# An AdaLN mixture-of-experts layer on one core: expert weights loaded without a wait, and closing sums split between TensorE and VectorE

**Profiler page.** The page is one execution under the profiler, slowest core; times in us unless marked ns, Lnnn a source line. Parts: engine busy times, 40 slices in busy tenths (PEclk is TensorE's granted clock), DMA queues, the critical chain, the costliest instruction groups (busy, mean ns, idle before and its releaser), DMA issues.

```text
span 613.7 us, 10642 instructions
## 1 busy us (share of the span) xinstructions
PE 555.6 (91%) x3060; PEld 305.1 (50%) x3061; DVE 365.5 (60%) x875; ACT 260.0 (42%) x527; POOL 230.7 (38%) x298
## 2 busy tenths in 40 slices
PE   4989999999999999999998885898999999999950
PEld 3453233333433334234342465747988988975340
DVE  6386667677688775898765452423444444426961
ACT  3114546655766556564766213411433433440100
POOL 6100000000302823038227530675666666673633
PEclk9977999999999999999999997999999999999976
DMA  7242145100501314112033494424556455408800
GB/s 222 42 130 93 36 96 146 28 19 6 110 15 38 106 47 103 23 39 96 19 145 140 160 280 118 122 94 134 180 173 186 148 164 167 116 1 317 305 30 34
DMA packets 42352, 67.99 MB, mean 111 GB/s; under 512 B 9105, under 2 KB 32023, under 8 KB 41952
## 3 DMA queue, kind: packets, MB, share of 16 engines
q1 hardware_dynamic: 30216, 45.62, 26.7%
q0 software_dynamic: 7680, 17.67, 7.9%
q10 hardware_dynamic: 4416, 4.20, 2.1%
HBM read 38.93 MB, written 27.51 MB: 108 GB/s over the span
## 4 chain that ended last, share of the span: by engine, by line
PE 73%; DVE 9%; POOL 7%; DMA 4%; issue 4%; ACT 1%; SPq 1%; POOLq 0%; ACTq 0%; DVEq 0%
PE ps L935 21%; PE ps L948 9%; PE ps L1173 9%; PE ps L1208 6%; PE ps L884 5%; POOL dispatched L568 5%; PE ps L1158 3%; PE ps L906 3%; PE ps L1032 3%; PE ps L893 3%; DMA xe<-dispatched 3%; DVE max_q L1296 2%; PE ps L1026 2%; PE ps L961 2%; PE ps L870 2%
## 5 line engine op out<-in xcount | busy, mean ns | idle before, releaser
L1296 DVE TENSOR_REDUCE max_q<-ps 128x1 f32<-128x512 f32 x256 | 163.7, 685 | 74.7 <-PE ps L906 73.0
L754 ACT ACTIVATE probs<-ps 128x512 f32<-128x512 f32 x256 | 138.0, 596 | 100.8 <-PE ps L935 100.5
L583 POOL DMA_INDIRECT results<-y_sb,dest x96 | 93.6, 975 | 77.8 <-ACT y_sb L800 39.8
L906 PE MATMUL ps<-k_even,q_even 31*128 31x512 f32 x256 | 76.1, 715 | 1.1 <-DMA k_even<-qk_raw 1.1
L935 PE MATMUL ps<-q_even,k_even 32*128 32x512 f32 x256 | 76.2, 654 | 0.9 <-DVE max_q L1296 0.9
L906 PE MATMUL ps<-k_odd,q_odd 31*128 31x512 f32 x256 | 73.5, 639 | 0.0
L1173 PE MATMUL ps<-up_sb,oT 128*128 x384 | 71.6, 330 | 0.5 <-issue 0.5
L935 PE MATMUL ps<-q_odd,k_odd 32*128 32x512 f32 x256 | 71.3, 637 | 0.0
L1173 PEld LDWEIGHTS ps<-up_sb,oT 128*128 128x128 f32 x384 | 62.3, 193 | 1.1 <-issue 1.1
L541 POOL TENSOR_TENSOR rstd<-veps,mhalf 128x4 f32<-128x4 f32 x4 | 4.1, 1036 | 133.2 <-DVE veps L1378 129.6
L1208 PE MATMUL ps<-down_sb,e_hidT 96*128 x192 | 49.8, 382 | 4.5 <-ACT e_hidT L808 4.5
(11 more groups left out here) (208 smaller groups left out, 794.8 us busy)
## 6 DMA issues: line engine op xcount, KB each, us to landing
xe<-dispatched SPq DMA_DIRECT2D x96, 129.0 KB, 2.1
up_sb<-results SPq DMA_DIRECT2D x16, 512.0 KB, 5.7
up_sb<-in_up SPq DMA_DIRECT2D x2, 3072.0 KB, 10.8
dispatched<-pad_rows SPq DMA_DIRECT2D x33, 129.0 KB, 5.1
down_sb<-in_down SPq DMA_DIRECT2D x1, 3072.0 KB, 24.9
x<-in_x ACTq DMA_DIRECT2D x4, 512.0 KB, 4.8
out<-x ACTq DMA_DIRECT2D x16, 128.0 KB, 2.6
mod_b<-modulation SPq DMA_DIRECT2D x1, 1536.0 KB, 12.6
```

Of the source, the lines that this page charges most:

```text
L583: pool.indirect_dma_start(out=yk, out_offset=bass.IndirectOffsetOnAxis(ap=dest[:, n:n + 1], axis=0), in_=y_sb[:, n % (2 * YP), :], in_offs ...
L754: act.activation(probs[:, u % 8, :], ps[:, st_bank(t.b, g, u), :], ACT.Exp).then_inc(exp_done, 1)
L906: pe.matmul(ps[:, banks[u % len(banks)], :], q_rows[b % 2][32 * i:32 * i + ONE, g, qt * P:(qt + 1) * P], k_rows[b % 2][32 * i:32 * i + ONE ...
L1296: dve.tensor_reduce(max_q[:, g % 2, qt, i:i + 1], ps[:, banks[(16 * g + n) % len(banks)], :], AXX, ALU.max).then_inc(max_done, 1)
```

**Old kernel.**

| | us |
|---|---|
| median of three runs | 616.5 |
| the profiled execution | 615.47, span 613.7 |
| granted TensorE clock, 348 to 354, 372 to 378, 378 to 384 | 0.74, 0.50, 0.98 |
| TensorE busy from 366 to 372 | 0.13 of 6.00 |
| last GpSimd addition to x ends | 605.5 |
| busy in the span: PE, DVE, ACT, POOL | 555.6, 365.5, 260.0, 230.7 |

**Computes.**

```python
x = x + gate1 * attention(modulate(norm(x)))      # 16 heads of 16
h = modulate(norm(x))                             # per batch, shift and scale from c @ wmod
routing_weights = softmax(h @ gate_w.T)           # 32 experts, 4 kept per token
topk_w, topk_idx = top_k(routing_weights, 4)
topk_w = topk_w / sum(topk_w)
shared_out = (silu(h @ sg.T) * (h @ su.T)) @ sd.T # 512 hidden, every token
y = sigmoid(h @ shared_expert_gate.T) * shared_out
y += sum over the token's 4 experts of w_e * ((silu(gate) * up) @ dn_w.T)   # 96 hidden
out = x + gate2 * y
```

**Modification.** SyncE issues the rest of the expert weights as soon as the last attention product is done; the wait for the dispatch of batch 2 now stands behind them, ahead of the xe loads. In the finish section the turning of h_odd (HT), the logits and the order of VectorE's routing work each move one or two names later, and ranks and counts go behind pair 2. In the closing stage TensorE sums the four rows of every even tile (four products with the identity into PSUM bank 0 or 1), VectorE those of every odd tile with one reduction; VectorE multiplies both by the gate, and GpSimd only adds to x. Before, VectorE and GpSimd added in two steps, GpSimd one tile in four. The shared network there uses four banks instead of six, and is cut differently among the tiles.

```diff
-    BANKS = (4, 5, 7, 6, 2, 3)
+    BANKS = (4, 5, 7, 6)
...
-        cuts = {0: (0, 7), 1: (7, 8), 4: (8, 9), 5: (9, 10), 8: (10, 13), 9: (13, 14), 12: (14, 16), 14: (16, 18), NT: (18, 20)}
-        return self.shared[slice(*cuts.get(t, (0, 0)))]
+    def part(self, n):
+        cuts = (0, 9, 10, 13, 16, 18, 19, 20)
+        return self.shared[cuts[n]:cuts[n + 1]] if n + 1 < len(cuts) else []
...  SyncE
             sp.wait_ge(pv_done, 4 * NG * B)
-            for j in range(TJ):
-                sp.wait_ge(disp[j], 16 * (B - 1) * TOPK)
             sp.dma_start(up_sb[:, E * 2 * DM:2 * E * 2 * DM], up[P:2 * P, :]).then_inc(up_ld, 16)
             sp.dma_start(down_sb[:, :], down).then_inc(up_ld, 16)
...
             sp.wait_ge(tab_s, 1)
+            for j in range(TJ):
+                sp.wait_ge(disp[j], 16 * (B - 1) * TOPK)
             written(sp, fin, "SU3@0")
...
+                    sp.wait_ge(part_s if t % 2 else sum_full, (t - CR) // 2 + 1)
...  GpSimd: closing stage, its own sums left out
+                pool.wait_ge(prod_s, t + 1)
+                pool.tensor_tensor(x[:, t * D:(t + 1) * D], x[:, t * D:(t + 1) * D], y_sb[:, t % CR, :], ALU.add).then_inc(x3_done, 1)
...  ScalarE, finish: tanh_gate(0, 3) ahead of h2T_out
+                tanh_gate(0, 3)
                 for k in range(KD):
                     h2T_out(t, k)
-                tanh_gate(0, 3)
...  ScalarE, closing stage
+            for c in range(2):
+                tanh_gate(B - 1, c)
             for t in range(NT):
-                if t in (5, 8, 10):
-                    for c in {5: (0, 1), 8: (2,), 10: (3,)}[t]:
-                        tanh_gate(B - 1, c)
+                if t in (2, 4):
+                    tanh_gate(B - 1, 1 + t // 2)
...  TensorE, finish
-                    if name == "SU2@0":
+                    if name == "SU3@0":
                         pe.wait_ge(h2_norm, TJ * t.b)
                         for k in range(KD):
                             rows_to_columns(t, f"HT{k}", h2[(t.b - 1) % 2], k)
-                    if name == "SU3@0":
+                    if name == "SD0@0":
                         logits(t)
...  TensorE, first pairs
-                    if begun is None and r == 1:
+                    if begun is None and r == 2:
                         ranks(fin)
                         counts(fin)
...  TensorE, closing stage
-            for name in late.shared:
+            for name in late.part(0):
                 shared(name)
+            for n in range(NT // 2):
+                t = 2 * n
+                pe.wait_ge(comb_ld[t % CR], 16 * (t // CR) + 16)
+                if n >= 2:
+                    pe.wait_ge(prod_s, 2 * n - 3)
+                for k in range(TOPK):
+                    mm = pe.matmul(ps[:, n % 2, 0:D], ident[:, :], comb[:, t % CR, k * D:(k + 1) * D], start=(k == 0), stop=(k == TOPK - 1))
+                mm.then_inc(sum_full, 1)
+                for name in late.part(n + 1):
+                    shared(name)
...  VectorE, finish: SD0@0 ahead of the routing, SD1@0 behind it
-                    if name[1] != "D":
+                    if name != "SD1@0":
                         shared(name)
...
-                for c in range(2):
-                    shared(f"SD{c}@0")
+                shared("SD1@0")
...  VectorE, closing stage
+            for name in late.part(0):
+                shared(name)
+            for n in range(NT // 2):
+                odd = 2 * n + 1
+                dve.wait_ge(comb_ld[odd % CR], 16 * (odd // CR) + 16)
+                if n >= 2:
+                    dve.wait_ge(prod_s, 2 * n - 2)
+                dve.tensor_reduce(gtmp[:, n % 2, :], comb[:, odd % CR, :].rearrange("p (k d) -> p d k", k=TOPK), AXX, ALU.add).then_inc(part_s, 1)
+                dve.wait_ge(sum_full, n + 1)
+                gated_sum(2 * n, ps[:, n % 2, 0:D])
+                dve.wait_ge(part_s, n + 1)
+                gated_sum(odd, gtmp[:, n % 2, :])
+                for name in late.part(n + 1):
+                    if name[1] == "D":
+                        dve.wait_ge(prod_s, 2 * n + 2)
+                    shared(name)
```

More of the change, by code:

```diff
@@ L152, in __init__ @@
         for n, name in enumerate(self.shared):
-            self.take(name, self.BANKS[n % len(self.BANKS)], used)
-    def in_front_of(self, t):
-        cuts = {0: (0, 7), 1: (7, 8), 4: (8, 9), 5: (9, 10), 8: (10, 13), 9: (13, 14), 12: (14, 16), 14: (16, 18), NT: (18, 20)}
-        return self.shared[slice(*cuts.get(t, (0, 0)))]
+            self.take(name, self.BANKS[n % 4], used)
+    def part(self, n):
+        cuts = (0, 9, 10, 13, 16, 18, 19, 20)
+        return self.shared[cuts[n]:cuts[n + 1]] if n + 1 < len(cuts) else []
 def adaln_moe_kernel(nc, x_in, wq, wk, wv, wo, gate, up, down, sgate, sup, sdown, c_in, wmod_in, out):
@@ L289, in adaln_moe_kernel @@
         comb_ld = [sem(f"comb_ld{i}") for i in range(CR)]
-        part_s, prod_s, x3_done, stored, late_s = (sem(n) for n in ("part_s", "prod_s", "x3_done", "stored", "late_s"))
+        part_s, sum_full, prod_s, x3_done, stored, late_s = (sem(n) for n in ("part_s", "sum_full", "prod_s", "x3_done", "stored", "late_s"))
         passed = sem("passed")
@@ L347, in st_bank @@
             return ST[(16 * NG * b + 16 * g + n) % 3]
[L349 to L355, removed]
         def hidden_bank(q, r):
@@ L598, in _ @@
             for t in range(NT):
[L599 to L610, removed]
                 if t >= 2 * TJ:
                     pool.wait_ge(late_s, (t - 2 * TJ) // 2 + 1)
-                pool.tensor_tensor(x[:, t * D:(t + 1) * D], x[:, t * D:(t + 1) * D], add, ALU.add).then_inc(x3_done, 1)
+                pool.wait_ge(prod_s, t + 1)
+                pool.tensor_tensor(x[:, t * D:(t + 1) * D], x[:, t * D:(t + 1) * D], y_sb[:, t % CR, :], ALU.add).then_inc(x3_done, 1)
                 pool.wait_ge(x3_done, t + 1)
@@ L1726, in _, with gated_sum @@
             gated(PAIRS - 1, XP - 1)
-            def closing_sum(t):
+            def gated_sum(t, total):
                 b = t // TJ
[L1731 to L1734, removed]
                 if t >= CR:
                     dve.wait_ge(x3_done, t - CR + 1)
-                dve.tensor_tensor(y_sb[:, t % CR, :], four[:, 0:D], mod_b[:, (3 * b + 2) * D:(3 * b + 3) * D], ALU.mult).then_inc(prod_s, 1)
-            for t in range(NT):
-                for name in late.in_front_of(t):
+                dve.tensor_tensor(y_sb[:, t % CR, :], total, mod_b[:, (3 * b + 2) * D:(3 * b + 3) * D], ALU.mult).then_inc(prod_s, 1)
+            for name in late.part(0):
[13 more added lines that the diff above has]
+                        dve.wait_ge(prod_s, 2 * n + 2)
                     shared(name)
[L1742 to L1745, removed]
 def kernel(**inputs):
```

**Effect.** Slower: a run takes 1.2% more time than it did.

The changed kernel takes 624.0 us (median of four runs, 623.18 to 624.64) against 616.64 us for the kernel before beside it: ratio 1.0119, interval 1.0096 to 1.0142, some 7.4 us. The profiled execution took 622.35 us, with a span of 620.6 us, 6.9 us more than before. Of these 6.9 us, 4.5 had arisen when the closing stage began (its first shared product starts at 550.76 us, before at 546.23), and 2.4 arose in it.

The account below looks back on a forecast made before the run. The prediction took the middle stretch (late weights delaying the expert pairs) and the closing stage (VectorE setting the pace) to bound the end: 616.5 - 9 - 2 = 605.5 us, range 599.5 to 611.

Parts of the forecast that it names:

- some 3 us late: Middle stretch: batch 2's dispatch scatters, sharing the DMA engines with the earlier weights, may end this much late.
- 9 us of gain forecast for the middle: Middle stretch: without SyncE's wait, the expert pairs start at 365 us instead of 374.15.
- strongest rival: Weights slow the chained scatters, cancelling their gain; slow reductions add 3 us in the closing stage: 619 us; slower side 0.05.
- the slower side: Whole kernel: the outcome slower by over 0.2%, given chance 0.05.
- The warmer clock that was forecast: Middle stretch: a warmer TensorE clock gives perhaps 1 us; ranks one pair later cost about as much.
- A gain of 2 us was forecast: Closing stage: VectorE sets the pace at 3.1 us a pair; last addition ends near 603.3 us instead of 605.5.
- 49 us of work: Closing stage: TensorE's estimated work from 546.2 us, including half the four-way sums, claimed not to limit.

**Why the prediction was wrong.**

**The outcome.** A gain of 11 us was forecast, to 605.5 us, and a loss of 7.4 was measured. The main cause: GpSimd scatters the rows of batch 2 to DRAM, and six megabytes of expert weights, issued 13 us earlier, now move at the same time. The scatters took up to 21.0 us to land instead of at most 4.5. Each waits for the one four before it, so GpSimd, which starts the second normalisation of batch 3 when the last has landed, did so at 363.68 us instead of 348.18, 15.5 us late. Everything from there to the first expert pair follows it. With the wait ahead of the weights put back alone, the kernel took 619.47 us, ratio 1.0042 to the kernel before instead of 1.0119: 4.7 of the 7.4 us. The traces put some 2.4 us of the rest in the closing stage.

**What held.** The reading of the kernel before was right: the weights were issued late, TensorE stood 8 us idle for the xe loads behind them, and issued at 334.65 us the weights landed near 360.6, where 361 to 363 was forecast. The first pair no longer waited for xe.

**The step that failed.** The forecast let the scatters of batch 2 share the DMA engines with the weights and end "some 3 us late". That term was mis-sized: it was 15.5 us. These 12.5 us make most of the 13.7 us between the 9 us of gain forecast for the middle and the 4.7 us by which the pairs started late. The prediction named this mechanism as its strongest rival, at 619 us, where it costs only as much as the early weights gain, and gave the slower side only 0.05; the trace of the kernel before showed the scatters with the DMA engines three quarters free (share 0.25), and nothing about how they fare beside another queue.

**Why the scatters suffered so much.** It goes with the size of the other queue's packets. In the window from 336 to 346 us of the changed kernel the weights' queue moved 146 packets with 3.33 MB, 23 KB each, while a scattered row is 1 KB. With the same bytes as packets of 8 KB, issued within 3.8 us, no scatter took more than 8.0 us and the kernel took 616.2 us; as packets of 2 KB none took more than 7.2 us and it took 614.53 us, ratio 0.9951 (0.9923 to 0.9979). The Trainium skill, page "DMA: Bandwidth & Descriptors", section "Queues, rings and completion order", says that a DMA engine goes round its queues by whole packets and drains one before it switches; these runs agree, since the delay shrinks with the packet at equal traffic, but they don't show the turns themselves. Smaller packets also came as more loads (7 loads with 8 KB and 28 with 2 KB, instead of 2), and no run separates the two. The delay doesn't vanish: even with 2 KB the last scatter took 7 us, and why 2 KB is hardly better than 8 was not taken apart.

**The new order of the finish section.** It was forecast to let TensorE work on instead of waiting 2.79 us for h_odd. With the scatters in time it does: with the wait put back, TensorE no longer waits for h_odd, but then it waits 11.12 us for xe, and the pairs start at 373.82 us as they did at 374.15. With late scatters the traces show 4.2 us for it: with the early weights alone, in the old order, TensorE waits 18.82 us for h_odd instead of 15.11, and the pairs start 19.4 us after GpSimd goes on instead of 15.2. But 15 us of waiting is more than the shared work kept ahead of it can fill. The warmer clock that was forecast did come at the pairs, whose first turning took 1.04 us instead of 2.08. But the granted clock had been down to 0.50, 1.2 GHz, in the wait ahead, so eight products of the shared network took 4.63 us instead of 3.70.

**The closing stage.** A gain of 2 us was forecast, with VectorE at 3.1 us a pair of tiles as the limit and TensorE, with 49 us of work, not limiting. (A reduction of 2.1 us and two products of 0.42 make only 2.9 us.) The reduction was sized well: 1.92 us measured. But the shared products take TensorE some 41.6 us, so the 49 us leave some 0.9 us for the sum of a tile, and it costs 1.73. Each product of the program stands as two records in the profile, and 0.9 us is what half the records take. TensorE's work is then some 55 us, and it holds back the last shared product, which ends 52.7 us after the first begins, as in the kernel before. So the work taken from VectorE and GpSimd bought nothing up to there, and behind it VectorE still has two reductions ahead of the last addition: 8.4 us from the last shared product to the end of the additions instead of 6.5. The stage took 69.8 us instead of 67.5. With half of the sum's products left out, 0.86 us a tile as forecast, it took 65.2 us, 2.3 us less than before: at the forecast price of the sum the forecast gain is there. The strongest rival had this stage 3 us longer, but by slow reductions, and they were not slower than forecast; that its size came near is in part luck. The times say less than the traces: with the stage's edits alone the kernel took 617.92 us, ratio 1.0012 (0.9991 to 1.0032), which rules out the forecast gain and allows at most 2.0 us of loss. What is left of the 2.4 us is open.

**What to carry to other kernels.**

A bulk load moved into a stretch where another engine waits for small transfers must be priced by what it does to their latency, not by its own landing; look for a chain in which each small transfer waits for an earlier one. If it must overlap them, cut it into loads with small packets: here 24 and 32 KB cost the other queue up to 21 us a transfer, 8 KB up to 8. And count the records of one known product before a new one is priced from the rows: where a product stands as two, a price for one record is half of what it costs.

**What the runs showed of the hardware.**

- A scatter of 128 rows of 1 KB lands in 2.4 to 4.5 us, mostly 2.5, in the kernel before; in up to 7.2, 8.0 and 21.0 us while 6 MB go through another queue as packets of 2, 8, and 24 to 32 KB.
- With packets of 2 KB the DMA engines were still kept busy: the DMA share stayed above 0.75 from 336 to 360 us, with 216 to 388 GB/s in windows of 6 us.
- TensorE's granted clock was 0.78 from 354 to 360 us of the changed kernel and 0.50 from 360 to 366, both without work for it, and 0.99 from 371 to 373, after its work had come back at 367.08.
- VectorE's sum of four over 1024 elements a partition took 1.92 us, 1.9 ns an element, where its addition of two operands of 512 took 0.69 us, 1.3 ns an element. The Trainium skill, page "VectorE: DVE Perf Modes", section "The perf-mode tier table (the rule you actually need)", has both at its single rate in float32; here the reduction with four elements an output takes about four tenths longer for an element, and the measurement decides. With 32 elements an output (128x512 to 128x16) a reduction took 0.69 us, as the addition does.
